# Attention and expert layer on one core: order of the query tiles, transposes between the scores of the two heads, low parts on GpSimd

**Profile.** The page is one execution under the profiler, slowest core; times in us unless marked ns, Lnnn a source line. Parts: engine busy times, 40 slices in busy tenths (PEclk is TensorE's granted clock), DMA queues, the critical chain, the costliest instruction groups (busy, mean ns, idle before and its releaser), DMA issues.

```text
span 1354.9 us, 32723 instructions
## 1 busy us (share of the span) xinstructions
PE 1282.8 (95%) x12636; PEld 912.2 (67%) x12636; DVE 1100.6 (81%) x2265; ACT 867.2 (64%) x1907; POOL 443.5 (33%) x576
## 2 busy tenths in 40 slices
PE   4899999999999999999999999999999999969898
PEld 2566666666666666666666666666666666648787
DVE  5888888878888888888888888788888888968886
ACT  3666666776676767766666666767676676634443
POOL 3423232333333333333333333333333332322322
PEclk8999999999999999999999999999999999989999
DMA  6122222212111122222222222121112222000000
GB/s 183 48 48 48 48 48 48 48 40 48 40 33 34 46 48 48 48 48 48 49 48 48 48 48 48 40 48 36 32 38 48 48 48 64 2 1 8 17 15 24
DMA packets 34325, 59.65 MB, mean 44 GB/s; under 512 B 7104, under 2 KB 17408, under 8 KB 34176
## 3 DMA queue, kind: packets, MB, share of 16 engines
q1 hardware_dynamic: 29952, 55.50, 17.1%
q10 hardware_dynamic: 4224, 2.10, 0.5%
HBM read 5.15 MB, written 2.10 MB: 5 GB/s over the span
## 4 chain that ended last, share of the span: by engine, by line
PE 64%; DVE 23%; ACT 6%; issue 5%; POOL 1%; DMA 1%; SPq 0%; ACTq 0%; DVEq 0%; POOLq 0%
PE s_ps L901 22%; PE o_ps L927 15%; DVE neg_max L643 12%; PE turned L912 10%; PE m_ps L876 5%; ACT probs L460 4%; PE m_ps L868 3%; DVE s_ps L649 3%; PE m_ps L870 2%; PE m_ps L869 2%; PE turned L1067 2%; DVE k_low L618 1%; DVE heads L662 1%; ACT probsT L470 1%; PE turned L1057 1%
## 5 line engine op out<-in xcount | busy, mean ns | idle before, releaser
L643 DVE TENSOR_REDUCE neg_max<-s_ps 128x1 f32<-128x1024 f32 x512 | 623.9, 1219 | 74.0 <-PE s_ps L901 73.9
L380 POOL TENSOR_SCALAR probs<-probs,rden 128x640 f32<-128x640 f32 (+7 forms) x512 | 375.2, 745 | 766.6 <-DVE rden L658 766.6
L470 ACT COPY probsT<-turned 128x640 f32<-128x640 f32 (+7 forms) x512 | 327.1, 639 | 285.7 <-PE turned L912 281.8
L460 ACT ACTIVATE probs<-s_ps,neg_max 128x640 f32<-128x640 f32 (+7 forms) x512 | 381.3, 746 | 83.0 <-DVE s_ps L649 82.2
L927 PE MATMUL o_ps<-probsT,v 128*64 128x256 f32 (+1 forms) x2688 | 299.8, 359 | 2.0 <-ACT probsT L470 1.9
L912 PEld LDWEIGHTS turned<-ident,probs 64*128 64x128 f32 x4608 | 196.5, 138 | 129.7 <-issue 72.8
L901 PE MATMUL s_ps<-k_high,q_high 64*128 64x512 f32 x512 | 236.9, 463 | 16.9 <-ACT probs L460 9.8
L912 PE MATMUL turned<-ident,probs 64*128 64x64 f32 x4608 | 242.2, 228 | 9.1 <-POOL probs L380 3.5
L901 PE MATMUL s_ps<-k_high_swap,q_high_swap 64*128 64x512 f32 x512 | 237.7, 464 | 10.9 <-ACT probs L460 9.3
L927 PEld LDWEIGHTS o_ps<-probsT,v 128*64 128x64 f32 x2688 | 165.3, 137 | 105.4 <-issue 45.3
L901 PE MATMUL s_ps<-k_low,q_high 64*128 64x512 f32 x512 | 201.6, 394 | 0.0
(11 more groups left out here) (135 smaller groups left out, 1577.5 us busy)
## 6 DMA issues: line engine op xcount, KB each, us to landing
q_high_swap<-q_high SPq DMA_DIRECT2D x64, 256.0 KB, 3.5
q_low_swap<-q_low SPq DMA_DIRECT2D x64, 256.0 KB, 4.7
k_high_swap<-k_high SPq DMA_DIRECT2D x64, 128.0 KB, 2.9
k_low_swap<-k_low SPq DMA_DIRECT2D x64, 128.0 KB, 3.0
stream<-in_L_attn_x SPq DMA_DIRECT2D x4, 512.0 KB, 5.9
out<-wqk ACTq DMA_DIRECT2D x8, 256.0 KB, 2.3
wo<-in_L_attn_Wo SPq DMA_DIRECT2D x1, 512.0 KB, 6.8
wqk<-in_L_attn_Wq SPq DMA_DIRECT2D x1, 448.0 KB, 6.5
```

The costliest lines, as they stand in the source:

```text
L380: nc.gpsimd.tensor_scalar(pr[:, 0:(t + 1) * P], pr[:, 0:(t + 1) * P], rden[:, s:s + 1], 1.0, ALU.mult, ALU.mult).then_inc(scaled, 1)
L460: nc.scalar.activation(probs[s % P_SLOTS][:, 0:(t + 1) * P], s_ps[s % 2][:, 0:(t + 1) * P], ACT.Exp, bias=neg_max[:, s:s + 1], accum_out=e ...
L470: nc.scalar.copy(buf[:, 0:t + 1, tile_cols(t % 2)].rearrange("p j (r q) -> p r j q", r=2), turned[:, :, 0:(t + 1) * DH].rearrange("p r (j ...
L643: nc.vector.tensor_reduce(neg_max[:, s:s + 1], s_ps[s % 2][:], AX.X, ALU.max, negate=True)\
```

**Old kernel.**

| | us |
|---|---|
| time, median of 3 runs (1358.93 to 1359.2) | 1359.05 |
| the profiled execution's own time | 1356.77 |
| its span in the trace | 1354.9 |
| TensorE busy | 1282.8 (95%) |
| VectorE busy | 1100.6 (81%) |
| ScalarE busy | 867.2 (64%) |
| GpSimd busy | 443.5 (33%) |
| granted TensorE clock, mean, share of full speed | 0.988 |

**Reference program.**

```python
h = layernorm(x)
q, k, v = heads(h @ Wq), *heads(h @ Wkv)
s = einsum('bhid,bhjd->bhij', q * 64 ** -0.5, k)
p = where(causal_mask, 0.0, exp(s - max(s, axis=-1)))      # the maximum runs over all keys
o = einsum('bhij,bhjd->bhid', p, v) / (sum(p, axis=-1) + 1e-8)
x = x + merge(o) @ Wo + bo
g = layernorm(x)
x = x + routed_experts(g) + shared_expert(g)                # top 4 of 8 experts, sigmoid routing
```

**Change tried.** The query tiles are taken in the order 0, 7, 6, 1, 2, 5, 4, 3. The products with the values are grouped as tiles (0, 7), (1, 6), (2, 5), (3, 4), and each group is done in two halves, one per block. The transposes of both heads of a block go together, in one burst for tiles 0 to 3 and in two for tiles 4 to 7 (12 bursts a pair instead of 16); the first burst stands between the scores of the two heads. The copy of the heads' output moves from VectorE to ScalarE. For q and k ScalarE makes one copy of full width, from which GpSimd makes the high and the low part. The order of VectorE's steps in a block is maximum, mask, denominators, maximum, reciprocals, mask. Buffers: six for the probabilities instead of eight, three for their transposes instead of two, two new ones for the wide copies. The diff is cut; the lines that it takes out stand in the listing of the kernel before.

```diff
-P_SLOTS = 8
-LAG_T = 4
+P_SLOTS = 6
 LAG_DOWN = 2
-UNITS = {0: ("q", 0), 1: ("q", 1), 2: ("k", 0), 3: ("k", 1),
-         4: ("project", 1), 5: ("v", 0), 6: ("v", 1), 7: ("project", 0)}
-VALUES = {0: ((1, 2, 0, 4),), 1: ((1, 2, 4, 6), (1, 3, 0, 1)), 2: ((1, 3, 1, 5),), 3: ((1, 3, 5, 8),),
+ORDER = (0, 7, 6, 1, 2, 5, 4, 3)
+GROUPS = [tuple(sorted(ORDER[2 * g:2 * g + 2])) for g in range(4)]
+PLACES = [(0, 3), (1, 2), (0, 3), (1, 2)]
+UNITS = (("q", 0), ("q", 1), ("project", 0), ("k", 0), ("k", 1), ("project", 1), ("v", 0), ("v", 1))
+LATER_X = {0: ((1, 0, False),), 1: ((1, 1, False),), 2: ((2, 0, False), (2, 1, True)), 3: ((3, 0, False),),
+           5: ((3, 1, True),)}
...
+        probsT = [sb(f"probsT{i}", [P, TB + 1, 2, P]) for i in range(3)]
+        wide = [sb(f"wide{i}", [P, HALF]) for i in range(2)]
...
+        def tile_of(block):
+            return ORDER[block % BLOCKS]
+        def bursts(block):
+            t = tile_of(block)
+            return [(0, t + 1)] if t < 4 else [(0, (t + 2) // 2), ((t + 2) // 2, t + 1)]
+        def bursts_before(block):
+            return block // BLOCKS * 12 + sum(len(bursts(k)) for k in range(block % BLOCKS))
...
+        def products(g):
+            short, long = GROUPS[g]
+            rest = [(j, 1, False, False) for j in range(short + 1, long + 1)]
+            if short == 0:
+                return [(0, 0, True, True), (0, 1, True, False)] + rest[:-1] + [(long, 1, False, True)]
+            return [(0, None, True, False)] + rest + [(j, None, False, j == short) for j in range(1, short + 1)]
+        def middle(g):
+            columns = [2 if tile is None else 1 for _, tile, _, _ in products(g)]
+            return min(k for k in range(len(columns)) if 2 * sum(columns[:k]) >= sum(columns))
...
+            def scale(block, h):
+                s = 2 * block + h
+                t, pr = tile_of(block), probs[s % P_SLOTS]
+                pool.wait_ge(rden_ready, block + 1)
+                nc.gpsimd.tensor_scalar(pr[:, 0:(t + 1) * P], pr[:, 0:(t + 1) * P],
+                                        rden[:, s % STEPS:s % STEPS + 1], 1.0,
                                         ALU.mult, ALU.mult).then_inc(scaled, 1)
+            def split(m, what, c):
+                i = PARTS.index((what, c))
+                high, rest = (q_high, q_low) if what == "q" else (k_high, k_low)
+                pool.wait_ge(wide_ready, (m - 1) * 4 + i + 1)
+                nc.gpsimd.tensor_scalar(high[m % 2][:, half(c)], wide[i % 2][:], 1.0, 1.0,
+                                        ALU.mult, ALU.mult).then_inc(high_ready, 1)
+                pool.wait_ge(high_ready, m * 4 + i + 1)
+                nc.gpsimd.tensor_tensor(rest[m % 2][:, half(c)], wide[i % 2][:],
+                                        high[m % 2][:, half(c)].bitcast(F32), ALU.subtract).then_inc(low_ready, 1)
             for n in range(PAIRS):
+                for e in range(BLOCKS):
+                    for h in range(2):
+                        scale(n * BLOCKS + e, h)
+                    if UNITS[e][0] in "qk" and n + 1 < PAIRS:
+                        split(n + 1, *UNITS[e])
...
+            def exps(block, h):
+                s, t = 2 * block + h, tile_of(block)
+                at_least(sc, t_ready, bursts_before(block - P_SLOTS // 2 + 1))
+                sc.wait_ge(max_ready, s + 1)
+                nc.scalar.activation(probs[s % P_SLOTS][:, 0:(t + 1) * P], s_ps[h][:, 0:(t + 1) * P],
+                                     ACT.Exp, bias=neg_max[:, s % STEPS:s % STEPS + 1],
+                                     accum_out=exp_sum[:, s % STEPS:s % STEPS + 1]).then_inc(exp_done, 1)
+            def take_T(block, k):
+                group = block // 2
+                j0, j1 = bursts(block)[k]
+                short = GROUPS[group % 4][0]
+                row = 0 if tile_of(block) == short else short + 1
+                at_least(sc, pv_done, group - 2)
+                sc.wait_ge(t_ready, bursts_before(block) + k + 1)
                 nc.scalar.copy(
+                    probsT[group % 3][:, row + j0:row + j1, :, :].rearrange("p j h (r q) -> p r (j h) q", r=2),
+                    turned[:, :, 0:2 * (j1 - j0) * DH].rearrange("p r (k q) -> p r k q", q=DH)).then_inc(t_taken, 1)
+            def take_wide(m, what, c):
+                i = PARTS.index((what, c))
+                sc.wait_ge(filled, m * 4 + i + 1)
+                at_least(sc, low_ready, m * 4 + i - 1)
+                nc.scalar.activation(wide[i % 2][:], m_ps[:], ACT.Copy,
+                                     scale=QSCALE if what == "q" else 1.0).then_inc(wide_ready, 1)
+            def take_heads(n, c):
+                sc.wait_ge(pv_done, n * 4 + 2 * (c + 1))
+                at_least(sc, projected, (n - 1) * 2 + c + 1)
+                nc.scalar.copy(heads[:, half(c)], o_ps[:]).then_inc(o_taken, 1)
...
+                    block = n * BLOCKS + e
+                    if block > 0:
+                        exps(block - 1, 1)
+                        take_unit(*divmod(block - 1, BLOCKS))
+                    if block >= 2:
+                        take_T(block - 2, 0)
+                    exps(block, 0)
+                    if block >= 2 and len(bursts(block - 2)) > 1:
+                        take_T(block - 2, 1)
...
+            def denominators(block):
+                e = block % BLOCKS
+                dve.wait_ge(exp_done, 2 * block + 2)
+                nc.vector.tensor_scalar(den[:, 2 * e:2 * e + 2], exp_sum[:, 2 * e:2 * e + 2], DEN_EPS, None,
                                         ALU.add).then_inc(den_summed, 1)
+            def invert(block):
+                e = block % BLOCKS
+                dve.wait_ge(den_summed, block + 1)
+                nc.vector.reciprocal(rden[:, 2 * e:2 * e + 2], den[:, 2 * e:2 * e + 2]).then_inc(rden_ready, 1)
...
+                    row_max(block, 0)
+                    mask(block, 0)
+                    if block > 0:
+                        denominators(block - 1)
+                    row_max(block, 1)
+                    if block > 0:
+                        invert(block - 1)
+                    mask(block, 1)
...
+            def transposes(block, k):
+                pe.wait_ge(scaled, 2 * block + 2)
+                at_least(pe, t_taken, bursts_before(block) + k)
+                place = 0
+                for j in range(*bursts(block)[k]):
+                    for h in range(2):
+                        for r in range(2):
+                            rows = slice(r * DH, (r + 1) * DH)
+                            last = nc.tensor.transpose(turned[:, r, place * DH:(place + 1) * DH],
+                                                       probs[(2 * block + h) % P_SLOTS][rows, tile_cols(j)],
+                                                       ident[rows, rows])
+                        place += 1
                 last.then_inc(t_ready, 1)
+            def values(group, second):
+                n, g = divmod(group, 4)
+                (short, _), (a, b) = GROUPS[g], PLACES[g]
+                every, some = products(g), (slice(middle(g), None) if second else slice(0, middle(g)))
+                buf = probsT[group % 3]
+                if not second:
+                    pe.wait_ge(t_taken, bursts_before(2 * group + 2))
+                    pe.wait_ge(v_taken, n * 2 + 2)
+                    if g % 2 == 0:
+                        at_least(pe, o_taken, n * 2 + g // 2)
+                    if group == 0:
+                        pe.wait_ge(xT_ready, 7)
+                for j, tile, start, stop in every[some]:
+                    if tile is None:
+                        rows, places = slice(j, j + short + 2, short + 1), slice(a, b + 1, b - a)
+                    elif tile == 0:
+                        rows, places = slice(j, j + 1), slice(a, a + 1)
+                    else:
+                        rows, places = slice(short + 1 + j, short + 2 + j), slice(b, b + 1)
                     for h in range(2):
+                        last = nc.tensor.matmul(
+                            o_ps[h * DH:(h + 1) * DH, :].rearrange("p (t q) -> p t q", q=P)[:, places, :],
+                            v[n % 2][:, j, h * DH:(h + 1) * DH], buf[:, rows, h, :], start=start, stop=stop)
+                if second:
+                    last.then_inc(pv_done, 1)
...
+                    scores_of(block, 0)
+                    if block >= 2:
+                        transposes(block - 2, 0)
+                    scores_of(block, 1)
+                    if block >= 2 and len(bursts(block - 2)) > 1:
+                        transposes(block - 2, 1)
+                    if block >= 4:
+                        values((block - 4) // 2, block % 2 == 1)
                     unit(n, e)
...
```

More of the change, by code:

```diff
@@ L130, in build @@
         rden = sb("rden", [P, STEPS])
[L134 to L136 removed]
+        ffn_in = [xT[:, (6 + i) * HALF:(7 + i) * HALF].rearrange("p (t d) -> p t d", d=D) for i in range(2)]
```

(182 more changed lines are left out.)

63 lines of the change are left out of this document (13 added, 50 removed).

**Effect.** The edit cost 8.5% of the run time.

The changed kernel takes 1473.41 us (1473.18 to 1474.01) against 1358.99: the ratio is 1.0846, 95% interval 1.0827 to 1.0865. It is slower by 114 us.

A forecast was written before the change was run, and what follows sets the result against it. TensorE was taken to set the attention stage's time: 34.9 us of work plus 2.2 of waits made 37.1 us per pair for 36.0, some 31 times, +34 us, 1393 rounded down to 1390 us, range 1338 to 1420.

The forecast's parts named there:

- GpSimd's scaling late: Before the transposes: reciprocals at 3.8 us instead of 2.1, then scaling 2.21 us; TensorE waits some 2.2 us per pair.
- 12 transpose bursts for sixteen save 0.2: TensorE's transposes, per head pair: twelve bursts in place of sixteen take 0.2 us off its work.
- The sum of the forecast: Attention stage, per head pair: 34.9 us of TensorE work plus 2.2 of waiting, 37.1 us for 36.0.
- The sentence on ScalarE: ScalarE in the attention stage: fuller by the heads copy but mostly in time; no size given.
- The terms for TensorE's own work: TensorE per pair: +0.3 us for value products, +0.6 for scores with transposes between them, -0.2 for fewer bursts; near 34.9.
- The base: TensorE in one head pair before the change: about 34.2 us of own work and some 1.8 us of waits in 36.0.
- the case that the kernel gets faster: Blocks even out, GpSimd's lateness vanishes in neighbours' slack: 35.3 us per pair, about 1337 us; chance 0.29 of over 0.2% faster.

**Why the prediction was right or wrong.**

The main cause: TensorE stands at its transposes, and for two reasons. The change puts a burst of transposes between the scores of the two heads, where the scaled probabilities aren't ready yet, because the reciprocals now stand behind the second row maximum, and for tiles 4 to 7 a second burst asks for the one PSUM buffer before ScalarE has copied the first one out of it. The idle time before the transposes rose from 9.1 to 96.3 us. Moving the second burst behind the products with the values and taking the reciprocals around the first row maximum took 124 us away, from 1473.4 to 1349.8 us, with nothing else of the change undone.

The direction was right, slower, and so was one mechanism. The forecast said that the reciprocals behind the second row maximum make GpSimd's scaling late, and that TensorE waits some 2.2 us per pair for it. With denominators and reciprocals alone put back around the first row maximum the time fell by 69 us, which is 2.2 us for each of 31 pairs. That the two numbers agree is in part luck. The forecast put 1.3 us of the 2.2 on the longest tile, where the pair read shows 0.64 us of idle time, and 0.2 to 0.3 us on three others, of which one (tile 5) shows 0.51 us. It knew nothing of the hold of VectorE's denominator step by GpSimd's low parts, which the same change brings: with that step replaced by one that isn't held the time fell by 14 us. And without any wait for the copies, as the forecast had it, the late scaling costs 2.8 us per pair: the kernel with only the second burst moved behind the products took 1437.3 us, and 87.5 us less with the reciprocals put back as well.

The step that failed is the count of waits: "12 transpose bursts for sixteen save 0.2" looked at the bursts as work only and put the wait of a second burst for the copy of the first at nothing. Where both heads' scores, 1.5 us, lay between two bursts before, only one head's 0.75 us does now, and the copy of up to 1.0 us plus its signals, 1.24 us from the end of the first burst to the second, no longer fits. The saving is four bursts a pair; the cost is a wait in each of the four long tiles. With the second burst moved behind the products the time fell by 36 us while the scaling was still late, and by 54 us (1404.0 to 1349.8) once it was not, 1.7 us per pair. The sum of the forecast was 37.1 us per pair, 34.9 of work and 2.2 of waiting. With these 1.7 it is 38.8, and 39.5 was measured. The other 0.7 us are the difference between the 34.9 and the 35.6 us that a pair took without the two waits. Counted in the other order, the late scaling costs 2.8 us and the copy wait 1.2 us, so in either order the copy wait is the largest part that the sum lacks, though not the only one. With the 1.7 us the forecast would have been some 1446 us (1359 + 31 x 2.8), above the top of its range, 1420; the measured 1473 needs the rest as well.

The sentence on ScalarE, that it is fuller but mostly in time, asked the wrong thing of it. Its busy share was 63% after (925.8 us) and 64% before (867.2 us). What counted was the latency of one copy between two uses of one buffer, and not how full the engine is.

The terms for TensorE's own work, +0.7 us a pair from single-width products and from scores that begin behind other work, less four bursts, were not measured one by one. The busy time without the two waits is 1285.0 us against 1282.8 before, under 0.1 us a pair more; but the busy time before held hidden waits too, so this doesn't show the terms wrong. The base may have been low: the forecast took a pair's work before to be 34.2 us, where the trace has TensorE busy for 35.4 of the 36.0 us, and without the two waits for 35.4 of 35.6. How much of these 35.4 us is work stays open, and with it where the 0.7 us come from. The pair without the two waits took 35.6 us (from the scores of a pair's second block at 500.91 to the same of the next pair at 536.54), against the 35.3 that the forecast gave for the case that the kernel gets faster, and the kernel came out 0.8% faster than the one before. So the way to a faster kernel was real. It was closed by two orders of instructions, and slack in the neighbouring blocks did not open it.

What stays open: which part of the change brings the 10 us by which the kernel without the waits beats the one before. VectorE's relief, the alternating tiles and the fewer bursts were not tried one by one.

**What to carry to other kernels.**

When work is moved between two uses of a single buffer, add up what stands between the uses and set it against the whole way of the engine that empties it (signal, copy, signal), whatever that engine's busy share. When an order on one engine changes, follow each value that leaves it to its last reader: reciprocals that come later by a row maximum and a mask (1.22 and 0.30 us) cost 69 us here. And two waits in a row are tried together as well as alone, for each hides part of the other (36 and 69 us alone, 124 together).

**What the runs showed of the hardware.**

GpSimd's subtraction of two SBUF operands held up a tiny VectorE operation that reads and writes SBUF: an addition over 128 x 2 elements took up to 1.06 us instead of 0.16 and ended 0.02 to 0.03 us after GpSimd's 1.29 us low part. The row maxima, which read PSUM, kept their 1.22 us in the mean, and a reciprocal of 128 x 2 in the same place took 0.155 us in the mean and at most 0.16 us, also where it began while a low part ran (91 of 256).

A TensorE that waits shows part of the wait as busy time: 13,404 matmul records covered 1317.1 us with the two waits and 1285.0 us without them. Added up one by one, the same records came to 4196 and 4181 us, only 0.4% apart, so they last nearly as long but overlap less: a burst of transposes that needn't wait starts 0.16 us before the recorded end of the scores ahead of it, one that waits starts after it. So the rise of busy time in a profile isn't by itself a rise of work.
